# Transformer layer on eight cores: keys in one run behind the values, and own, edge and sink keys mixed into two tiles

**Trace summary.** How to read it: one execution, slowest core, us unless ns; L and a number is a source line. 1 busy time by engine, 2 the same in 40 slices (tenths; PEclk the granted TensorE clock), 3 DMA queues, 4 the chain that set the end, 5 groups by cost and what they waited for, 6 DMA issues and landing times.

```text
span 1841.8 us, 22222 instructions; the slowest of 8 cores (1838.8 to 1841.8 us)
## 1 busy us (share of the span) xinstructions
PE 1798.3 (98%) x8576; PEld 824.4 (45%) x8576; DVE 470.6 (26%) x686; ACT 387.0 (21%) x574; POOL 124.8 (7%) x240
## 2 busy tenths in 40 slices
PE   3999999999999999999999999999999999999997
PEld 2544444444444444444444444444444444444443
DVE  4620455466621100211101112101101211101257
ACT  2432777756420000000000000000000000000014
POOL 0000110000000000000000000000000000000000
PEclk9999999999999999999999999999999999999999
DMA  9731783324664555454554555455555454554547
GB/s 239 218 50 27 123 126 47 60 65 128 160 114 70 79 82 74 75 80 69 79 82 69 79 82 74 74 75 75 79 82 75 74 80 69 79 81 69 81 83 249
DMA packets 42006, 169.38 MB, mean 92 GB/s; under 512 B 4784, under 2 KB 4912, under 8 KB 37424
## 3 DMA queue, kind: packets, MB, share of 16 engines
q0 software_dynamic: 33408, 121.65, 44.2%
q1 hardware_dynamic: 8496, 46.30, 8.1%
HBM read 274.89 MB, written 14.68 MB: 157 GB/s over the span
## 4 chain that ended last, share of the span: by engine, by line
PE 95%; DVE 2%; DMA 2%; issue 1%; ACT 1%; POOL 0%; DVEq 0%; ACTq 0%; POOLq 0%; SPq 0%
PE ps L476 48%; PE ps L505 23%; PE ps L441 5%; PE ps L430 5%; PE ps L366 3%; PE ps L357 3%; PE ps L392 3%; PE ps L408 3%; PE ps L372 1%; DMA wvb<-wv_pe 1%; PE ps L349 1%; DVE bn L556 1%; DMA xt<-x_tiles 1%; PE ps L418 0%; DMA wbf<-wd_pe 0%
## 5 line engine op out<-in xcount | busy, mean ns | idle before, releaser
L476 PE MATMUL ps<-qyh,wbf 128*128 128x512 bf16 x4096 | 885.0, 379 | 0.0
L476 PEld LDWEIGHTS ps<-qyh,wbf 128*128 128x128 bf16 x4096 | 400.7, 98 | 482.8
L505 PE MATMUL ps<-wbf,a_sb 128*128 128x512 bf16 x2048 | 442.8, 379 | 1.0 <-DMA wbf<-wd_pe 1.0
L836 ACT ACTIVATE silu<-ps 128x512 f32<-128x512 f32 x128 | 76.3, 597 | 1118.5 <-PE ps L476 1118.5
L505 PEld LDWEIGHTS ps<-wbf,a_sb 128*128 128x128 bf16 x2048 | 200.3, 98 | 242.9 <-issue 1.5
L680 DVE TENSOR_TENSOR a_sb<-silu,ps 128x512 bf16<-128x512 f32 x128 | 87.9, 687 | 784.8 <-PE ps L476 784.3
L335 POOL DMA_DIRECT2D wbf<-wgu_pe x128 | 67.5, 528 | 962.6 <-PE ps L476 632.7
L695 DVE TENSOR_TENSOR out_tm<-out_tm,ps 128x512 f32<-128x512 f32 x96 | 65.6, 684 | 217.7 <-PE ps L505 217.5
L441 PE MATMUL ps<-wob,qyh 128*128 128x512 bf16 x512 | 119.1, 379 | 1.0 <-DVE qyh L624 1.0
L430 PE MATMUL ps<-h1own,wqr 128*128 128x512 bf16 x384 | 113.9, 379 | 2.3 <-ACT zi L803 1.9
L774 ACT ACTIVATE pt<-ps 128x1024 bf16<-128x1024 f32 x104 | 106.5, 1024 | 24.8 <-PE ps L392 16.5
(11 more groups left out here) (64 smaller groups left out, 723.5 us busy)
## 6 DMA issues: line engine op xcount, KB each, us to landing
wbf<-wgu_pe POOLq DMA_DIRECT2D x128, 512.0 KB, 6.4
wbf<-wd_pe POOLq DMA_DIRECT2D x64, 512.0 KB, 6.3
xt<-x_tiles SPq DMA_DIRECT2D x15, 1024.0 KB, 10.1
wqr<-wq_pe POOLq DMA_DIRECT2D x16, 512.0 KB, 6.5
wob<-wo_t POOLq DMA_DIRECT2D x16, 512.0 KB, 20.3
xo<-x_tiles SPq DMA_DIRECT2D x8, 1024.0 KB, 7.8
x_out<-out_tm SPq DMA_DIRECT2D x14, 512.0 KB, 5.6
x2s<-row SPq DMA_DIRECT2D x6, 1024.0 KB, 9.8
```

Of the source, the lines that this page charges most:

```text
L476: mm = t.matmul(FP[n % 4][part], wbf[w % NRING].ap()[:, c * 128:(c + 1) * 128], _ap(qyh, ts * 8192 + c * 128, [[16384, 128], [2048, 4], [1 ...
L505: mm = t.matmul(bk, a_sb.ap()[:, ic * 1024 + tt * 128:ic * 1024 + (tt + 1) * 128], wbf[w % NRING].ap()[:, i * 512:(i + 1) * 512], start=(i ...
L836: a.activation(silu_t[n % 2].ap(), FP[n % 4][0], AF.Silu).then_inc(a_silu, 1)
```

**Timings so far.**

- time, median of 3: 1843.26 us (1843.16 to 1843.27)
- profiled execution, its own time: 1843.33 us
- its span, slowest core: 1841.8 us (cores 1838.8 to 1841.8)
- TensorE busy: 1798.3 us, 98%
- VectorE, ScalarE, GpSimd busy: 470.6, 387.0, 124.8 us
- share of TensorE in the chain that ended last: 95%
- feed-forward matmuls (L476, L505), share of that chain: 48% and 23%
- score and value matmuls (L392, L408): 240 each

**Task.**

```
q = LN(x) @ Wq.T   (16 heads of 128);  k, v = LN(x) @ Wk.T, @ Wv.T   (4 kv heads)
mask = (j <= i) & (j >= i - 1023)  |  (j < 4) & (j <= i or i >= 4)     # band of 1024 and 4 sinks
y = softmax(mask(q k / sqrt(128))) v ;   x = x + LN(y @ Wo.T)
h = silu(LN(x) @ Wg.T) * (LN(x) @ Wu.T)  (8192 wide);   x = x + LN(h @ Wd.T)
```

**Patch.** The keys' matmuls move behind all values. Wv's four chunks are issued by GpSimd when the first quarter of x tile 0 has landed; Wk's from tile 9 on, Wq's from tile 15 on. For units with p >= 4 the own, edge and sink tiles are packed into two: a tile `far` (half of the edge, half of the own tile) for all 512 columns, and a second tile that is `low` for the first 64 queries of each head and `high` for the other 64, each a matmul of 256 columns in pieces of 64. The keys are laid out for it by ScalarE's copies (a group's keys take 2560 columns, not 2048, some keys stored twice), the values by 24 copies of VectorE behind the keys. Buffers move to make room: three Wo blocks go to the Wq ring and load behind its last uses, and three blocks of the feed-forward ring load when Wo is done. Core of the diff:

```diff
+def key_at(pos):
+    if pos % 2 == 0:
+        return 1536 + 64 * pos
+    p = (pos - 1) // 2
+    return 384 * (7 - p) if p >= 4 else 384 * (3 - p) + 192
 def groups_of(p):
-                [(own - 3, 4), (own - 2, 5)], [(own - 1, 8), (0, 9)]]
+                [(own - 3, 4), (own - 2, 5)], [(own - 1, 8)]]
...
-    if _n0 in (7, 10, 13):
-        K1 += [("k", m, (_n0 - 7) // 3) for m in range(4)]
 K1.append(("v", 15, 0))
-K1 += [("k", m, 3) for m in range(4)]
+K1 += [("k", m, y) for y in range(4) for m in range(4)]
...
# GpSimd
-        load_wv(0)
...
+        g.wait_ge(d_x0[0], 16)
+        for c in range(4):
+            load_wv(c)
         for m in range(4):
-            g.wait_ge(p_k1, I1["t", (2, 4, 5, 6)[m], 1] + 1)
+            g.wait_ge(p_k1, I1["t", 9 + m, 1] + 1)
...
-        g.wait_ge(p_k1, I1["t", 11, 1] + 1)
+        g.wait_ge(p_k1, I1["t", 15, 1] + 1)
...
+        for c in range(5, 8):
+            g.wait_ge(*wq_used(7 + c))
+            g.dma_start(out=wob[c].ap(), in_=wo[c, :, :]).then_inc(d_wo, 16)
...
-            if w < 4:
-                g.wait_ge(*wq_used(12 + w))
+            if w == 0:
+                g.wait_ge(*wq_used(15))
+            elif w < 5:
+                g.wait_ge(p_y, 32)
             elif w < NRING:
-                g.wait_ge(p_y, 32)
+                g.wait_ge(p_c, 56)
# TensorE, scores
+            if ORD[s] >= 4 and g == 0:
+                at = kv * 2560 + key_at(2 * ORD[s] + 1)
+                t.matmul(SB[k % 2][:, 0:512], kf.ap()[:, at + 256:at + 384],
+                         qyh.ap()[:, s * 2048 + kv * 512:s * 2048 + (kv + 1) * 512],
+                         start=True, stop=True, skip_group_check=True)
+                t.matmul(_ap(ps_t, 1024 * (k % 2) + 512, [[4096, 128], [128, 4], [1, 64]]), kf.ap()[:, at + 128:at + 256],
+                         _ap(qyh, s * 2048 + kv * 512, [[16384, 128], [128, 4], [1, 64]]),
+                         start=True, stop=True, skip_group_check=True)
+                t.matmul(_ap(ps_t, 1024 * (k % 2) + 576, [[4096, 128], [128, 4], [1, 64]]),
+                         kf.ap()[:, at + 64:at + 192],
+                         _ap(qyh, s * 2048 + kv * 512 + 64, [[16384, 128], [128, 4], [1, 64]]),
+                         start=True, stop=True, skip_group_check=True).then_inc(p_s, 1)
+                return
# TensorE, values: the same with v_far, v_low, v_high behind t.wait_ge(v_mix, 8 - ORD[s])
# VectorE, behind the last keys
+        def mixtures(i):
+            own, edge = [512 * tile_of(pos) for pos, _ in groups_of(7 - i)[0]]
+            sink = 512 * tile_of(0)
+            to = slice(512 * i, 512 * (i + 1))
+            v.tensor_copy(v_far.ap()[0:64, to], vt.ap()[64:128, edge:edge + 512])
+            v.tensor_copy(v_far.ap()[64:128, to], vt.ap()[0:64, own:own + 512])
...
# ScalarE, keys
-                a.copy(kf.ap()[:, x * 2048 + y * 512:x * 2048 + (y + 1) * 512], bk).then_inc(a_k1, 1)
+                at = x * 2560
+                if y < 2:
+                    a.copy(own, ...); a.copy(again, ...)       # own tiles, and their first halves again
+                    for j in (0, 2):
+                        to = at + key_at(2 * ORD[4 * y + j] + 1)
+                        ac = a.copy(kf.ap()[:, to:to + 128], bk[:, 128 * j:128 * (j + 1)])
+                else:
+                    if y == 2:                                  # the sinks, four times
+                        a.copy(_ap(kf, at + 128, [[10240, 128], [384, 4], [1, 64]]),
+                               _ap(ps_t, 512 * (i % 8), [[4096, 128], [0, 4], [1, 64]]))
+                    ac = a.copy(kf.ap()[:, at + 512 * y + 512:at + 512 * y + 1024], bk)
+                ac.then_inc(a_k1, 1)
# ScalarE, weights of the last group of p >= 4
-                a.activation(pt[u % 2].ap()[0:SINK, 4608:5120], SB[k % 2][0:SINK, 512:1024], AF.Exp,
-                             scale=SCALE).then_inc(a_e, 1)
# VectorE, sums of weights: the last group adds 512 columns, not 1024
```

More of the change, by code:

```diff
@@ L140, in build_nc @@
     wd = nc.dram_tensor("wd_pe", [64, 128, 2048], F32, kind="ExternalInput").ap()
-    mk = nc.dram_tensor("masks", [128, 512], BF16, kind="ExternalInput").ap()
+    mk = nc.dram_tensor("masks", [128, 640], BF16, kind="ExternalInput").ap()
     id16 = nc.dram_tensor("ident16", [128, 128], BF16, kind="ExternalInput").ap()
@@ L147, in build_nc @@
     BASE = nc.lookup_mloc(_probe).addr + 32
-    nc.alloc_sbuf_tensor("manual_region", [128, 208672], mybir.dt.uint8)
+    nc.alloc_sbuf_tensor("manual_region", [128, 211200], mybir.dt.uint8)
     def A(name, shape, dtype, offset):
         return nc.alloc_sbuf_tensor_at(name, shape, dtype, offset=BASE + offset)
-    R0, R1, R2, R3, R4, R5, R6, R7 = 0, 32768, 65536, 98304, 131072, 163840, 180224, 207872
+    R0, R1, R2, R3, R4, R5, R6, R7 = 0, 32768, 65536, 98304, 131072, 167936, 184320, 208896
     h1oth = A("h1oth", [128, 16384], BF16, R0)
@@ L157, in build_nc @@
     xt = ([A(f"xt{i}", [128, 2048], F32, R2 + 8192 * i) for i in range(3)]
-          + [A(f"xt{3 + i}", [128, 2048], F32, R6 + 10240 * i) for i in range(2)])
+          + [A(f"xt{3 + i}", [128, 2048], F32, R6 + 9216 * i) for i in range(2)])
     h1t = [A(f"h1t{i}", [128, 2048], BF16, R2 + 24576 + 4096 * i) for i in range(2)]
@@ L161, in build_nc @@
     wkb = A("wkb", [128, 8192], BF16, R3 + 16384)
-    kf = A("kf", [128, 8192], BF16, R4)
-    vt = A("vt", [128, 8192], BF16, R4 + 16384)
+    kf = A("kf", [128, 10240], BF16, R4)
+    vt = A("vt", [128, 8192], BF16, R4 + 20480)
     wqr = [A(f"wqr{i}", [128, 2048], BF16, R5 + 4096 * i) for i in range(4)]
     qyh = A("qyh", [128, 16384], BF16, R3)
[L167 to L170, removed]
+    wob = [A(f"wob{c}", [128, 2048], BF16,
+             R0 + 4096 * c if c < 5 else R5 + 4096 * (c - 5) if c < 8 else R2 + 4096 * (c - 8)) for c in range(16)]
+    v_far = A("v_far", [128, 2048], BF16, R0 + 20480)
+    v_low = A("v_low", [128, 2048], BF16, R0 + 24576)
+    v_high = A("v_high", [128, 2048], BF16, R0 + 28672)
+    pt = [A(f"pt{i}", [128, 4608], BF16, R6 + 9216 * i) for i in range(2)]
+    tq = A("tq", [128, 2048], BF16, R6 + 18432)
+    zi = A("zi", [128, 512], F32, R6 + 22528)
     row = ([A(f"row{i}", [128, 2048], F32, R1 + 8192 * i) for i in range(2)]
@@ L178, in build_nc @@
     out_tm = A("out_tm", [128, 16384], F32, R1)
-    wbf = ([A(f"wbf{i}", [128, 2048], BF16, R5 + 4096 * i) for i in range(4)]
-           + [A(f"wbf{4 + i}", [128, 2048], BF16, R4 + 16384 + 4096 * i) for i in range(4)])
+    wbf = ([A("wbf0", [128, 2048], BF16, R5 + 12288)]
+           + [A(f"wbf{1 + i}", [128, 2048], BF16, R4 + 20480 + 4096 * i) for i in range(4)]
+           + [A(f"wbf{5 + i}", [128, 2048], BF16, R5 + 4096 * i) for i in range(3)])
     x2r = [A(f"x2r{i}", [128, 2048], F32, R6 + 8192 * i) for i in range(2)]
@@ L186, in build_nc @@
     ones = A("ones", [128, 128], BF16, R7 + 256)
[L187 to L190, removed]
+    msk = A("msk", [128, 640], BF16, R7 + 512)
+    eps_sb = A("eps_sb", [128, 1], F32, R7 + 1792)
+    ST = [(A(f"bn6_{i}", [128, 24], F32, R7 + 1824 + 96 * i), A(f"bn2_{i}", [128, 2], F32, R7 + 2016 + 32 * i),
+           A(f"rs_{i}", [128, 1], F32, R7 + 2080 + 32 * i), A(f"nm_{i}", [128, 1], F32, R7 + 2144 + 32 * i))
           for i in range(2)]
-    ps = nc.alloc_psum_tensor("ps", [128, 4096], F32).ap()
+    ps_t = nc.alloc_psum_tensor("ps", [128, 4096], F32)
+    ps = ps_t.ap()
     ps_bf = ps.bitcast(BF16)
@@ L226, in build_nc @@
     d_out = S("d_out")
+    v_mix = S("v_mix")
     g_const = S("g_const")
@@ L310, in load_wq @@
             g.dma_start(out=wqr[h % 4].ap(), in_=wq[h, :, :]).then_inc(d_wq[h % 4], 16)
-        g.wait_ge(p_k1, I1["t", 11, 1] + 1)
+        g.wait_ge(p_k1, I1["t", 15, 1] + 1)
         for h in range(8):
             load_wq(h)
-        g.wait_ge(p_k1, I1["t", 15, 1] + 1)
         for c in range(8, 16):
@@ L320, in gpsimd_program @@
         g.wait_ge(p_k1, I1["k", 3, 3] + 1)
-        for c in range(8):
+        for c in range(5):
             g.dma_start(out=wob[c].ap(), in_=wo[c, :, :]).then_inc(d_wo, 16)
@@ L389, in scores @@
                     t.wait_ge(a_r[(c - 1) % 2], USE["c", c - 1] + 1)
+            if ORD[s] >= 4 and g == 0:
[11 more added lines that the diff above has]
+                return
             for j, (pos, _) in enumerate(groups_of(ORD[s])[g]):
-                at = kv * 2048 + tile_of(pos) * 128
+                at = kv * 2560 + key_at(pos)
                 mm = t.matmul(SB[k % 2][:, 512 * j:512 * (j + 1)], kf.ap()[:, at:at + 128],
@@ L405, in values @@
                     t.wait_ge(v_y, u - 1)
-            for j, (pos, b) in enumerate(groups_of(ORD[s])[g]):
+            if ORD[s] >= 4 and g == 0:
+                t.wait_ge(v_mix, 8 - ORD[s])
+                at = (7 - ORD[s]) * 512 + kv * 128
+                t.matmul(YB[u % 2], v_far.ap()[:, at:at + 128], pt[u % 2].ap()[:, 3072:3584],
+                         start=True, stop=False, skip_group_check=True)
```

(56 more changed lines are left out.)

**After the run.** Run time stayed within half a per cent, down by 0.41%.

The changed kernel takes 1835.82 us, against 1843.21 us for the kernel before on the same chip: 7.39 us less, a ratio of 0.9959 with a 95% interval of 0.9947 to 0.9971.

The account below looks back on a forecast made before the run. TensorE was taken to bound the stages the change touches; 1843.3 us less 6.9 for fewer attention columns and 0.5 for the start gave 1835.9 us, range 1832.8 to 1838.8.

Parts of the forecast that it names:

- TensorE bounds the attention and work taken off it comes off the end: Attention stage: TensorE busy 150.4 of 152 us, ScalarE 120.6, so TensorE work removed shortens the time; work added elsewhere mostly costs nothing.
- a half of 256 columns costs half: Scores and values: a matmul's price follows its columns, so two 256-column halves cost what one of 512 did, 0.216 us.
- the rival: Scores and values: a 256-column half costs a whole, 64 halves give back 6.9 us, time stays 1843 us; within 0.2%: 0.08.
- The size, 6.9 us: Attention: 16 units have nine tiles in place of ten, in scores and values: 16 x 2 x 0.216 = 6.9 us less.
- the keys' new place costs nothing: First stage: the same 16 groups of 16 key matmuls run behind the values; VectorE just kept 4.34 us per tile.
- the earlier first tile brings next to nothing, 0.5 us: Kernel start: x tile 0 comes earlier, but later tiles still wait for Wv chunks; 0.5 us of gain counted.
- one step failed: Kernel start: the fourth tile's start on TensorE, at 41.8 us, should hardly move.
- Wv's later landing: Kernel start: Wv lands later by up to 2 us, set against the gain from the slow stretch.
- The slow stretch that vanished behind it: Behind the fourth tile's start: 1.86 + 5.36 us where the next tile takes 0.89 + 3.45; this may be won.

**Why the prediction was right.**

The prediction said 1835.9 us, 6.9 us off for fewer columns on TensorE and 0.5 us for the start; measured were 1835.82 us. The main cause of the gain is that the attention gives TensorE 32 x 512 columns less, in a stage in which TensorE hardly waits: from the first score matmul to the first feed-forward matmul all cores take 308.8 us where they took 315.2. With this mixing alone, with the keys, Wv and Wk in their old order, the kernel takes 1836.66 us against 1843.86 us on that chip; with the new order alone, 1843.36 us. That the total agrees within 0.1 us is in part luck: in the profiled executions the attention gave 6.4 us, the first stage of the slowest core gave nothing (its first score came 0.5 us later), and 1.5 us came from places that were not in the sum.

- **That TensorE bounds the attention and work taken off it comes off the end: right.** One matmul of 512 columns put back into the scores of each of the 16 units (those whose ten key tiles became nine) brought back 3.46 us in that stage, 16 times 0.216, while ScalarE and VectorE stayed as light as the change had made them. The values' half was not put back by itself.
- **That a half of 256 columns costs half: right, and the rival falls.** The rival was that halves cost as much as wholes, with 1843 us. The chain shows 0.11 us for each half, with its columns read and written in pieces of 64. The Trainium skill, "TensorE: Matmul & The Clock Gate", section "Wait — 56ns, not 53.3ns?", puts the step from one matmul to the next at full clock at N over 2.4 GHz and about 2.5 ns; the trace agrees, with 0.89 us for 16 transposes of 128 columns and 0.216 us for 512.
- **The size, 6.9 us: a little too much.** The stage became 6.4 us shorter. Waits that were not in the sum take most of the rest: TensorE's idle times in the stage went from 4.2 to 4.5 us in the profiled executions, mostly at a row that ScalarE empties (0.8 us in place of 0.6) and at an issue (0.22 us in place of 0.14). Two halves, at 0.109 us from start to start, also take 0.002 us more than a whole, 0.1 us over the 32 pairs. About 0.1 us stays open.
- **That the keys' new place costs nothing: right to about half a microsecond, as far as few executions tell.** With the keys in one run (and Wk late) or in four rounds, Wv being issued first in both, the kernel takes 1837.1 to 1837.3 or 1836.66 us, and the first score starts on the slowest core at 189.2 or 189.0 us. VectorE kept up: in the changed kernel the tiles from the fifth on went by at 4.34 us each, and TensorE waited for none of them but the fifth, for 0.18 us, nor for anything at the keys and queries behind them. The 24 copies of 0.29 us that mix the values ran from 160.6 to 167.8 us, under the queries' matmuls.
- **That the earlier first tile brings next to nothing, 0.5 us: right in size as far as the runs tell, and right in its reason, but one step failed.** TensorE starts at 12.15 us in place of 21.80 and still comes to the first score at 187.85 us in place of 187.38 on the slowest cores. The reason given was that the later tiles still wait for chunks of Wv, and so it went: SyncE issues the load of the second tile when the second chunk of Wv has landed, which on the slowest cores was at 17.4 us and not at 16.1. The tile then landed at 27.1 us in place of 25.7, and VectorE did nothing for 15.1 us ahead of it. (Wv's later landing had been put at up to 2 us; here it was 1.3.) In that time TensorE met waits of 5.0 us for Wv, and the values of the first tile, and of the second behind it, ran at about half pace (6.43 us for the second's sixteen matmuls). The fourth tile's normalisation then waited 1.33 us for ScalarE, which stood behind those values, and its transposes started at 44.67 us, not at 41.82. This is the step that failed: the prediction had said that this start would hardly move, and it moved by 2.85 us. The slow stretch that vanished behind it (1.86 + 5.56 us, now 1.05 + 3.62) gave 2.4 us of that back. With Wv issued first again and all else as changed, the kernel took 1837.1 to 1837.3 us in two executions. For the changed kernel on that chip there are two estimates: 1843.86 - 7.39 gives 1836.5 us, and the kernel with a score matmul put back, less its 3.46 us, gives 1836.1. By these the new place of Wv brings 0.6 to 1.2 us, which is not clear of noise.
- **What was not in the sum.** In the profiled execution before, its slowest core waited 1.0 us for a block of Wd; that is taken for chance, as other cores of both kernels show such a wait or none. Behind the last matmul 0.3 us less go by. The two kernels without the mixing take 9.9 to 10.3 us there, over their cores, and the four with it 9.5 to 10.1, so it seems to come with the mixing or its moved buffers; how stays open.

**What to carry to other kernels.**

Where one engine is full for a whole stage, count the work that leaves that engine at the pace of the chain, not at the mean duration of a group: 0.216 us a matmul where the list said 379 ns. Masked tiles of which only parts are used can be packed, since a matmul cut into halves by columns cost here what it had cost whole. An earlier first tile was worth about a microsecond at most here, by estimate, because on the slowest core the second one did not come earlier: look at the landing that the engine behind it waits for next, and at what releases that load. Here it was a chunk of Wv, the very load that the change had moved behind the first tile.

**What the hardware showed unexpectedly.**

In the changed kernel the sixteen matmuls from 35.40 us on took 6.43 us where the next took 3.62 (most started 0.427 us apart, the next ones 0.216), behind idle times of 2.96, 4.18 and 1.31 us, and yet the granted clock of that stretch is given as 1.00, the level of 2.4 GHz:

```profile
32.00:42.00 10.00, 8.46 (x38) 4.20 (x39) 9.36 (x17) 2.40 (x5) 0.00 (x0) 1.00 1.00 332
```

In the kernel before, a like slow pair at 41.8 us, behind an idle time of 3.21 us, lies in a stretch that is given as 0.66, and as 0.50 from 42.5 to 46.5 us, where the steps are 0.427 us as well. But its first tile's values, at the same steps from 26 to 30 us, are given as 1.00. The pace of the matmuls, then, has to be read beside the granted clock. The Trainium skill, "TensorE: Matmul & The Clock Gate", section "Seeing it yourself", warns that the trace's events of the clock have been unreliable; this row fits that.

With Wv behind the first quarter of x tile 0, the cores of a neighbouring pair drew apart: the first scores started at 183.9 and 186.7 us on cores 1 and 0, at 184.3 and 187.1 on 4 and 5, at 184.1 and 187.9 on 7 and 6, and at 185.7 and 186.5 on 3 and 2. Before, all eight lay between 185.3 and 187.4 us. The mean of the eight came forward by 0.7 us and the latest did not, so that the slowest core, which makes the time, had nothing of it. The pairs part at x tile 1. In the three kernels that issue Wv late it landed 1.4 to 2.9 us earlier on one core of each of the twelve pairs than on the other, and always on the core where the first quarter had landed first, by 0.5 to 1.8 us, and Wv had thus been issued first. In the three that issue Wv first, x tile 1 landed within 0.1 to 1.1 us in a pair, though the first quarters lay up to 2.9 us apart. That the order of issue in a pair is the cause was not tried by itself.
